# Router logits of a soft mixture of experts as three fp32r products, with the low half of the turned tokens subtracted on VectorE

## Chip, cores and metric

One core of one Trainium2 chip runs the whole kernel. The metric is the device time of one execution in microseconds (us). Times are given as the median of several runs; the profile is that of one further execution, whose own time stands beside it. Engines are named as the profile names them: PE is TensorE's matmul stream, PEld its weight loads, DVE is VectorE, ACT is ScalarE, POOL is GpSimd, SP is SyncE.

## The reference

Two transformer blocks run on 8 sequences of 512 tokens with 128 features. The first adds a causal attention and a soft mixture of experts to its input, the second a differential attention and a top-2 mixture. The change lies in the soft mixture of the first block, whose core is this (8 experts of 64 slots make 512 slots):

```python
xn = rmsnorm(x, norm_gamma)
sn = rmsnorm(slot_embeds, slot_norm_gamma)
logits = jnp.einsum('bnd,esd->bnes', xn, sn)
dispatch = jax.nn.softmax(logits, axis=1)
b, n, e, s = logits.shape
combine = jax.nn.softmax(logits.reshape(b, n, e * s), axis=-1)
slots = jnp.einsum('bnd,bnes->besd', xn, dispatch)
```

For each sequence the logits are a 512 x 512 matrix with an inner length of 128. It is needed twice: softmax over slots for a token (combine) and softmax over tokens for a slot (dispatch).

## The kernel before

The program is a chain of stages, each with its own streams on five engines that are tied by semaphores. Stage A projects queries, keys and values. Stage C, which the change touches, makes the soft mixture's logits, both softmaxes and the slots, one sequence ("batch") after another. Expert networks, the causal attention, the second block and the top-2 mixture follow.

In stage C the work of a batch is cut into items. Their times in `c_item_times()` set one common order; every engine walks that order and skips the items that are not its own. `C_ROUNDS` sorts the items of two batches into one pass of a hardware loop that runs 4 times, with the items that are due early (the first ones of the next batch) moved to the pass before; a prologue runs the early items once. The items of batch b are:

- `g`: DVE normalises four 128-token tiles (four instructions at L1047) and multiplies by gamma (L1051) into `xg[:, b]`. `xg` has two buffers, so `g` of batch b+2 first waits for `s` of batch b (the semaphore `C_slots_psum`).
- `x`: PE turns `xg` with four transposes (L1785), and ACT copies the 128 x 512 result from its bank into `xgT` (L1500).
- `l` 0 to 7: PE makes one 128 x 512 block of logits (L1796), tokens by slots for u = 0 to 3 and slots by tokens for u = 4 to 7; DVE takes the negated row maximum (L1055); ACT takes the exponential with its row sum (L1512). `l` 0 waits for `xgT`.
- `c` 4 to 7: DVE inverts the row sum (L1059) and scales the row (L1060).
- `u` 0 to 7: PE turns the block back (four transposes, L1785). ACT copies u = 0 to 3 into `comb` (L1505), DVE copies u = 4 to 7 into `disp` (L1067).
- `s`: PE weighs the tokens into slots with four matmuls of `xg` by `disp` (L1801), after the DVE copy of u = 7; ACT copies the result (L1516).

In the profile a float32 matmul of PE is two MATMUL rows, so an `l` is two rows and `s` is eight. The banks of the turned blocks (`x` and `u`) rotate over three, those of the logits over four. Ahead of the stage, `snT` (the slots' embeddings, turned) is made once, by four transposes and an ACT copy (L1479). The eight sequences need 64 `l`; the early items of the last pass add four more, whose results nobody uses.

Of the kernel before, what the change touches and what calls it, by code (L numbers as in the profile page):

```python
# [5 lines left out]
ALU = mybir.AluOpType  # L6
# [219 lines left out]
def c_item_times():  # L226

    for b in range(2):
        t0 = 8 * b
        yield t0 - 4.0, ("g", b, 0)
        yield t0 - 2.3, ("x", b, 0)
        for u in range(8):
            yield t0 + u, ("l", b, u)
            if u >= 4:
                yield t0 + u + 1.8, ("c", b, u)
            yield t0 + u + (2.4 if u < 4 else 3.1), ("u", b, u)
        yield t0 + 11.4, ("s", b, 0)  # L240
# [3 lines left out]
    "g": lambda x: x[0] == "g", "turn": lambda x: x[0] in "xu", "l": lambda x: x[0] == "l",  # L244
# [110 lines left out]
def build(nc, x_in, wqkv_in, wo_in, bo_in, qlnw_in, qlnb_in, klnw_in, klnb_in, gam_in, sgam_in, slots_in,  # L355
# [3 lines left out]
    with ctx:  # L359
# [61 lines left out]
        snT = C("snT", [P, ES])  # L421
# [3 lines left out]
        xgT = C("xgT", [P, 2, T])  # L425
# [6 lines left out]
        b1, b2 = C("b1", [P, EXP * NJ]), C("b2", [P, EXP])  # L432
        hT = C("hT", [P, NJ, 512])
# [11 lines left out]
        C_lg, C_mx, C_ex, C_sc = sem("C_logits"), sem("C_max"), sem("C_exp"), sem("C_scaled")  # L445
        C_sp, C_ss2 = sem("C_slots_psum"), sem("C_slots_sbuf")
# [514 lines left out]
        def _(dve):  # L961
# [68 lines left out]

            def dve_round_c(it, first):
                skips = {"g": Skip(C_ROUNDS, dve, C_xg, "g"), "l": Skip(C_ROUNDS, dve, C_mx, "l"),
                         "c": Skip(C_ROUNDS, dve, C_sc, "c"), "u": Skip(C_ROUNDS, dve, C_td, "td")} if first else None
                for item in C_ROUNDS.order:
# [7 lines left out]
                    if kind == "g":  # L1042
# [9 lines left out]
                        dve.sem_inc(C_xg, 1)  # L1052
                    elif kind == "l":
# [383 lines left out]
        def _(act):  # L1437
# [41 lines left out]
            a.copy(snT[:], bank[0][:]).then_inc(C_sns, 1)  # L1479
# [239 lines left out]
        def _(pe):  # L1719
# [33 lines left out]
            pe.wait_ge(C_sns, 1)  # L1753
            pe.wait_ge(A_qs, TILES)

            def pe_round_c(it, first):
                skips = {"turn": Skip(C_ROUNDS, pe, C_tp, "turn"), "l": Skip(C_ROUNDS, pe, C_lg, "l"),
                         "s": Skip(C_ROUNDS, pe, C_sp, "s")} if first else None
                for item in C_ROUNDS.order:
# [412 lines left out]
```

## Time and profile before

| | |
|---|---|
| time before, median of 3 runs | 1215.93 us (1215.04 to 1216.56) |
| the profiled execution's own time | 1215.04 us |
| its span, first to last instruction | 1213.3 us |
| mean granted clock of TensorE | 0.899 of full speed |
| busy time of PE, PEld, DVE, ACT, POOL | 982.0, 637.4, 720.8, 624.5, 572.3 us |
| stage C, from `g` of the first batch to the last transposes | about 42.9 to 178.7 us of the span |

All moments are microseconds from the start of the span. A row of a timeline gives the start, the duration, and in brackets how long the engine stood idle before and what released it. Rows of one operation back to back overlap a little: a row's duration is longer than the step from its start to the next start, and it is the step that adds up.

### The profile page before, as it was taken

What the parts mean: (1) busy time and instruction counts of PE and PEld (TensorE: products, weight loads), DVE (VectorE), ACT (ScalarE), POOL (GpSimd) and SP (SyncE); (2) the same over time, 40 slices, a digit from 0 to 9 for tenths busy, and PEclk for the clock granted to TensorE, in tenths of its full rate; (3) what the DMA queues carried; (4) which work ended last, traced back from release to release, by engine and by line L of the source; (5) the groups of instructions that cost most, each with busy time, mean ns of one, the idle gap of its engine ahead of it and who ended that gap; (6) DMA issues with size and microseconds to landing.
All of it is one profiled execution on the core that took longest, in us unless ns stands there. A gap on an engine that the chain in (4) does not pass through costs nothing.

```text
span 1213.3 us, 20812 instructions
## 1 busy us (share of the span) xinstructions
PE 982.0 (81%) x6564; PEld 637.4 (53%) x6564; DVE 720.8 (59%) x1527; ACT 624.5 (51%) x1158; POOL 572.3 (47%) x641
## 2 busy tenths in 40 slices
PE   7699989988998998999995757677966658887890
PEld 4355544476554555555552524445644347876780
DVE  6677781036776776677773689987544542343244
ACT  6555554414876776777774433347644433222320
POOL 3300009262665666666322288962255525566561
PEclk9899999999999999999998877789877858888895
DMA  4011111352101011011000970001010012112108
GB/s 128 13 58 69 69 70 52 121 169 75 28 20 28 20 26 28 19 28 27 19 18 21 153 168 0 1 1 35 17 40 31 19 55 71 55 60 74 54 16 220
DMA packets 67229, 66.01 MB, mean 54 GB/s; under 512 B 6562, under 2 KB 60268, under 8 KB 65104
## 3 DMA queue, kind: packets, MB, share of 16 engines
q1 hardware_dynamic: 56784, 55.64, 17.3%
q0 software_dynamic: 4608, 6.64, 1.7%
q10 hardware_dynamic: 5760, 2.70, 0.9%
q8 instruction: 48, 0.79, 0.3%
q14 instruction: 29, 0.24, 0.1%
HBM read 29.94 MB, written 29.51 MB: 49 GB/s over the span
## 4 chain that ended last, share of the span: by engine, by line
PE 41%; DVE 15%; issue 6%; another core or an unknown queue 4%; ACT 4%; POOL 2%; DMA 1%; ACTq 1%; SPq 0%; DVEq 0%; POOLq 0%
PE banks L2113 6%; PE banks L1912 6%; PE banks L2121 5%; PE banks L1884 5%; PE banks L1898 5%; PE banks L1938 3%; PE banks L2062 2%; PE banks L1886 2%; DVE B_mneg L1109 2%; DVE D_ao L1262 2%; PE banks L2043 2%; PE banks L1951 1%; DVE D_gun L1257 1%; DVE D_dmx L1215 1%
## 5 line engine op out<-in xcount | busy, mean ns | idle before, releaser
L1109 DVE TENSOR_REDUCE B_mneg<-banks 128x2 f32<-128x256 f32 (+3 forms) x256 | 208.5, 824 | 79.8 <-PE banks L1886 71.3
L1562 ACT ACTIVATE B_pt<-banks 128x1024 f32<-128x1024 f32 (+3 forms) x256 | 178.7, 708 | 75.1 <-PE banks L1898 70.9
L774 POOL TENSOR_SCALAR_AFFINE_SELECT B_pt<-B_pt 128x512 f32<-128x512 f32 x128 | 81.2, 635 | 173.7 <-ACT B_pt L1562 164.7
L1884 PE MATMUL banks<-B_kp,B_qt 128*128 128x384 bf16 (+3 forms) x512 | 126.7, 301 | 1.8 <-DVE B_mneg L1109 0.7
L954 POOL DMA_INDIRECT y_dram<-F_yo,F_ide x80 | 80.7, 1009 | 93.5 <-DVE F_yo L1417 70.7
L1898 PE MATMUL banks<-B_qt,B_kp 128*128 128x256 bf16 (+3 forms) x512 | 112.9, 304 | 10.4 <-issue 5.5
L1706 ACT ACTIVATE F_gh<-banks 128x512 f32<-128x512 f32 (+1 forms) x96 | 47.7, 527 | 117.2 <-PE banks L2113 65.3
L913 POOL DMA_INDIRECT rows_dram<-F_xs,F_rowi x64 | 63.6, 994 | 88.5 <-DVE F_xs L1293 51.2
L1886 PE MATMUL banks<-B_mask_q,B_identb 128*128 128x128 bf16 x512 | 102.2, 220 | 0.0
L1912 PE MATMUL banks<-B_pt,B_vp 128*32 128x512 f32 (+3 forms) x1024 | 96.4, 448 | 1.5 <-ACT B_ot L1568 0.7
L1553 ACT COPY B_qt<-banks 128x1024 bf16<-128x1024 bf16 x64 | 64.6, 1009 | 25.8 <-PE banks L1938 24.9
L2121 PE MATMUL banks<-F_gw,F_gh 128*128 128x128 f32 x640 | 76.5, 277 | 0.0
L2121 PEld LDWEIGHTS banks<-F_gw,F_gh 128*128 128x128 f32 x640 | 75.7, 195 | 1.2
L2043 PE MATMUL banks<-D_qk 128*128 128x512 f32 x128 | 74.6, 669 | 0.0
L1417 DVE TENSOR_TENSOR F_yo<-banks,F_she 128x512 f32<-128x512 f32 (+1 forms) x24 | 14.5, 603 | 101.2 <-PE banks L2121 86.5
L1884 PEld LDWEIGHTS banks<-B_kp,B_qt 128*128 128x128 bf16 x512 | 50.1, 98 | 35.7 <-DVE B_mneg L1109 7.3
L1215 DVE TENSOR_REDUCE D_dmx<-banks 128x1 f32<-128x512 f32 x64 | 43.9, 685 | 40.3 <-remote 22.5
L1512 ACT ACTIVATE C_ec<-banks,C_nmax 128x512 f32<-128x512 f32 x68 | 47.0, 697 | 38.2 <-DVE C_nmax L1055 36.6
L1633 ACT ACTIVATE D_pr<-banks,D_dmx 128x512 f32<-128x512 f32 x64 | 44.2, 690 | 43.0 <-DVE D_dmx L1215 40.5
L2062 PE MATMUL banks<-D_vt,D_dfT 128*128 128x128 f32 x256 | 44.3, 327 | 26.9 <-ACT D_dfT L1641 16.6
L2113 PE MATMUL banks<-F_xh,F_w1h 128*128 128x512 f32 (+1 forms) x96 | 44.0, 459 | 26.9 <-issue 20.4
L899 POOL TENSOR_TENSOR D_prodv<-D_gex,D_q 128x64 f32<-128x64 f32 (+7 forms) x64 | 60.7, 987 | 10.2 <-ACT D_gex L1679 10.2
(269 smaller groups left out, 2234.0 us busy)
## 6 DMA issues: line engine op xcount, KB each, us to landing
comb_dram<-C_comb SPq DMA_DIRECT2D x8, 1024.0 KB, 3.8
C_cst<-comb_dram SPq DMA_DIRECT2D x8, 1024.0 KB, 5.0
B_kp<-B_kt SPq DMA_DIRECT2D x64, 128.0 KB, 2.4
rows_dram<-D_zeros SPq DMA_DIRECT2D x8, 650.0 KB, 17.2
F_xe<-rows_dram SPq DMA_DIRECT2D x8, 650.0 KB, 3.9
C_w<-w_in SPq DMA_DIRECT2D x16, 256.0 KB, 2.8
y_dram<-D_zeros SPq DMA_DIRECT2D x2, 2048.0 KB, 18.0
F_gw<-mw_in SPq DMA_DIRECT2D x16, 256.0 KB
```

The costliest lines, as they stand in the source:

```text
L774: g.affine_select(out=w, in_=w, compare_op=ALU.is_ge, fill=0.0, base=0, pattern=[[0, G], [1, P]], channel_multiplier=-1).then_inc(B_md, 1)
L954: pool.indirect_dma_start(out=y_dram[:, :], out_offset=bass.IndirectOffsetOnAxis(ap=ide[:, par, m:m + 1], axis=0), in_=yo[:, par, m, :], i ...
L1109: v.tensor_reduce(mneg[:, g % 2, qt, 2 * hp:2 * hp + 2], banks2[pair_of_banks(item)][:, :, 0:(qt + 1) * P], X, ALU.max, negate=True).then_ ...
L1562: a.activation(pt[:, 2 * hp:2 * hp + 2, PT_AT[kt]:PT_AT[kt] + w], banks2[pair_of_banks(item)][:, :, 0:w], ACT.Exp).then_inc(B_ex, 1)
L1884: t_.matmul(dst, qt1[:, g % 2, hp, qt * P:(qt + 1) * P], kp[:, g % NG, hp, h, 0:(qt + 1) * P], start=True, stop=False)
L1886: ins = t_.matmul(banks2[ring][:, h, qt * P:(qt + 1) * P], identb[:], mask_q[:], start=False, stop=True)
L1898: ins = t_.matmul(dst, kp[:, g % NG, hp, h, kt * P:(kt + 1) * P], qt2[:, g % 2, hp, kt * P:T], start=True, stop=True)
L1912: ins = t_.matmul(bank[7][SL * r:SL * r + SL, kt * P:T], vp[:, g // NG, kt, SL * h:SL * h + SL], pt[:, r, PT_AT[kt]:PT_AT[kt] + T - kt * P ...
L2043: t_.matmul(bank[2 + (n - 1) % 3][:], qk[:, b % 2, h, t * P:(t + 1) * P], qk[:, b % 2, 2 + h, :], start=True, stop=True).then_inc(D_sf, 1)
L2062: ins = t_.matmul(bank[0][:, t * D:(t + 1) * D], dfT[:, t % 2, m * P:(m + 1) * P], vt[:, b % 2, m, :], start=(m == 0), stop=(m == NT - 1))
L2113: ins = t_.matmul(bank[m][:, 0:n * P], w_[:, e, m * P:(m + 1) * P], x_[:, e, n0 * P:(n0 + n) * P], start=(i == 0), stop=(i == 2))
L2121: ins = t_.matmul(bank[4 + alt][:, t * D:(t + 1) * D], gh[:, alt, m, t * P:(t + 1) * P], gw2[:, e, m, :], start=(m == 0), stop=(m == NJ - 1))
```

## The change

Each float32 product of the logits becomes three products in fp32r (TensorE's one-pass format of four bytes). Both operands are split into a high part, which is the value rounded to fp32r, and a low part, which is the rest, again in fp32r: high by high, high by low, low by high, added in one bank.

- ACT's copy of the turned tokens now rounds and writes `xgh` (it was `xgT`), and that of the turned slots writes `snh`.
- DVE has a new item `xl` for each batch: it subtracts `xgh` from the same bank and writes `xgl`. Once, ahead of the stage, it makes `snl` likewise.
- `l` 0 of a batch waits for `xl` (semaphore `C_xgT_low`) instead of the ACT copy, and so does the next use of the bank of `x`.
- In the table of times `g` moves from -4.0 to -4.5, `x` from -2.3 to -3.2, and `xl` stands at -2.6.
- `snl` and `xgl` lie in memory that the expert stage uses later.

```diff
     for b in range(2):
         t0 = 8 * b
-        yield t0 - 4.0, ("g", b, 0)
-        yield t0 - 2.3, ("x", b, 0)
+        yield t0 - 4.5, ("g", b, 0)
+        yield t0 - 3.2, ("x", b, 0)
+        yield t0 - 2.6, ("xl", b, 0)
...
+            dve.wait_ge(C_sns, 1)
+            v.tensor_tensor(snl[:], bank[0][:], snh[:].bitcast(F32), ALU.subtract).then_inc(C_snl, 1)
+
             def dve_round_c(it, first):
...
+                    elif kind == "xl":
+                        wait(C_ta, "ta", "x", b, 0)
+                        turned = bank[C_TURN_BANKS[C_ROUNDS.streams["turn"].index(("x", b, 0)) % 3]]
+                        v.tensor_tensor(xgl[:, b, :], turned[:], xgh[:, b, :].bitcast(F32), ALU.subtract).then_inc(C_xl, 1)
...
-            a.copy(snT[:], bank[0][:]).then_inc(C_sns, 1)
+            a.copy(snh[:], bank[0][:]).then_inc(C_sns, 1)
...
-                            a.copy(xgT[:, b, :], src).then_inc(C_ta, 1)
+                            a.copy(xgh[:, b, :], src).then_inc(C_ta, 1)
...
-            pe.wait_ge(C_sns, 1)
+            pe.wait_ge(C_snl, 1)
...
-                        if before:
+                        if before and before[0] == "x":
+                            pe.wait_ge(C_xl, C_ROUNDS.value("xl", it, ("xl", *before[1:]), earlier))
+                        elif before:
...
                         if u == 0:
-                            wait(C_ta, "ta", "x", b, 0)
+                            wait(C_xl, "xl", "xl", b, 0)
                         k = (u % 4) * P
-                        left, right = (xgT[:, b, k:k + P], snT[:]) if u < 4 else (snT[:, k:k + P], xgT[:, b, :])
-                        t_.matmul(bank[2 + u % 4][:], left, right, start=True, stop=True).then_inc(C_lg, 1)
+                        if u < 4:
+                            (lh, ll), (rh, rl) = (xgh[:, b, k:k + P], xgl[:, b, k:k + P]), (snh[:], snl[:])
+                        else:
+                            (lh, ll), (rh, rl) = (snh[:, k:k + P], snl[:, k:k + P]), (xgh[:, b, :], xgl[:, b, :])
+                        t_.matmul(bank[2 + u % 4][:], lh, rh, start=True, stop=False)
+                        t_.matmul(bank[2 + u % 4][:], lh, rl, start=False, stop=False)
+                        t_.matmul(bank[2 + u % 4][:], ll, rh, start=False, stop=True).then_inc(C_lg, 1)
```

The table moves instructions on three engines. On DVE, right behind `g` of the coming batch, these rows stood before (maxima of `l` 4 and `l` 5, then `c` 4, the maximum of `l` 6, `c` 5):

```order
L1055 TENSOR_REDUCE C_nmax<-banks 128x1
L1041 REGISTER_ALU
L1055 TENSOR_REDUCE C_nmax<-banks 128x1
L1059 RECIPROCAL C_ersum<-C_esum 128x1
L52 REGISTER_ALU
L1060 TENSOR_SCALAR C_ec<-C_ec,C_ersum 128x512
L1041 REGISTER_ALU
L1055 TENSOR_REDUCE C_nmax<-banks 128x1
L1059 RECIPROCAL C_ersum<-C_esum 128x1
```

And these stand there now (line numbers are those of the changed kernel):

```order
L1068 TENSOR_REDUCE C_nmax<-banks 128x1
L1050 REGISTER_ALU
L1068 TENSOR_REDUCE C_nmax<-banks 128x1
L1050 REGISTER_ALU
L1065 TENSOR_TENSOR C_xg_l<-banks,C_xg_h 128x512
L1072 RECIPROCAL C_ersum<-C_esum 128x1
L52 REGISTER_ALU
L1073 TENSOR_SCALAR C_ec<-C_ec,C_ersum 128x512
L1050 REGISTER_ALU
L1068 TENSOR_REDUCE C_nmax<-banks 128x1
L1072 RECIPROCAL C_ersum<-C_esum 128x1
```

The subtraction `xl` has come between the maximum of `l` 5 and `c` 4; `g` itself stands where it stood. On PE, right behind `s`, the order before was `u` 1, `l` 4, `u` 2, `l` 5, `u` 3, `x`, then `l` 6 and 7:

```order
L1785 MATMUL banks<-ident,C_ec 128x128 x4
L1796 MATMUL banks<-C_xgT,C_snT 128x512
L1766 REGISTER_ALU
L1785 MATMUL banks<-ident,C_ec 128x128 x4
L1796 MATMUL banks<-C_xgT,C_snT 128x512
L1772 REGISTER_ALU
L1766 REGISTER_ALU
L1785 MATMUL banks<-ident,C_ec 128x128 x4
L1772 REGISTER_ALU
L1766 REGISTER_ALU
L1785 MATMUL banks<-ident,C_xg 128x128 x4
L1796 MATMUL banks<-C_xgT,C_snT 128x512 x2
```

Now it is `u` 1, `l` 4, `u` 2, `x`, `l` 5, and `u` 3 after these rows:

```order
L1802 MATMUL banks<-ident,C_ec 128x128 x4
L1816 MATMUL banks<-C_xg_h,C_sn_h 128x512
L1817 MATMUL banks<-C_xg_l,C_sn_h 128x512
L1818 MATMUL banks<-C_xg_h,C_sn_l 128x512
L1779 REGISTER_ALU
L1802 MATMUL banks<-ident,C_ec 128x128 x4
L1789 REGISTER_ALU
L1779 REGISTER_ALU
L1802 MATMUL banks<-ident,C_xg 128x128 x4
L1816 MATMUL banks<-C_xg_h,C_sn_h 128x512
L1817 MATMUL banks<-C_xg_l,C_sn_h 128x512
L1818 MATMUL banks<-C_xg_h,C_sn_l 128x512
```

The transposes of `x` now stand ahead of `l` 5 and `u` 3. On ACT the order before was exponential of `l` 4, copy of `u` 2, exponential of `l` 5, copy of `u` 3, copy of `x`:

```order
L1512 ACTIVATE C_ec,C_esum<-banks,C_nmax 128x512
L1495 REGISTER_ALU
L1505 COPY C_comb<-banks 128x4x128
L1495 REGISTER_ALU
L1512 ACTIVATE C_ec,C_esum<-banks,C_nmax 128x512
L1495 REGISTER_ALU
L1505 COPY C_comb<-banks 128x4x128
L1495 REGISTER_ALU
L1500 COPY C_xgT<-banks 128x512
```

Now the copy of `x` stands third:

```order
L1525 ACTIVATE C_ec,C_esum<-banks,C_nmax 128x512
L1508 REGISTER_ALU
L1518 COPY C_comb<-banks 128x4x128
L1508 REGISTER_ALU
L1513 CAST C_xg_h<-banks 128x512
L1508 REGISTER_ALU
L1525 ACTIVATE C_ec,C_esum<-banks,C_nmax 128x512
L1508 REGISTER_ALU
L1518 COPY C_comb<-banks 128x4x128
```

It has moved up two places, ahead of the exponential of `l` 5 and the copy of `u` 3.

## Rows read from the trace of the kernel before

**Rows 1.** The page's busy times of the whole execution.
```profile
PE 982.0 (81%) x6564; PEld 637.4 (53%) x6564; DVE 720.8 (59%) x1527; ACT 624.5 (51%) x1158; POOL 572.3 (47%) x641
```

**Rows 2.** Busy times of one batch's period, by windows: stretch, length, PE, PEld, DVE, ACT, POOL, PEclk.
```profile
100.61:116.16 15.55, 14.77 (x63) 8.10 (x62) 11.44 (x25) 8.82 (x23) 0.00 (x0) 1.00 0.16 67
```

**Rows 3.** Timeline of DVE over the same period.
```profile
100.61 1.15 DVE L1047 TENSOR_SCALAR C_xc<-x,st,C_xf 128x128 f32 x4 [3.55 <-PE banks L1801]
101.80 0.69 DVE L1051 TENSOR_TENSOR C_xg<-C_xc,C_gam 128x512 f32<-128x512 f32 x1
102.71 1.29 DVE L1055 TENSOR_REDUCE C_nmax<-banks 128x1 f32<-128x512 f32 x2 [0.22 <-DVE C_xg L1051]
104.25 0.16 DVE L1059 RECIPROCAL C_ersum<-C_esum 128x1 f32<-128x1 f32 x1 [0.24 <-ACT C_ec L1512]
...
104.84 0.69 DVE L1055 TENSOR_REDUCE C_nmax<-banks 128x1 f32<-128x512 f32 x1
...
111.41 0.68 DVE L1067 COPY C_disp<-banks 128x512 f32<-128x512 f32 x1
...
116.16 1.15 DVE L1047 TENSOR_SCALAR C_xc<-x,st,C_xf 128x128 f32 x4 [3.47 <-PE banks L1801]
```

**Rows 4.** Timeline of PE over the same period.
```profile
100.57 1.02 PE L1796 MATMUL banks<-C_xgT,C_snT 128*128 128x512 f32 x2
101.43 0.60 PE L1785 MATMUL banks<-ident,C_ec 128*128 128x128 f32 x4
...
112.15 3.70 PE L1801 MATMUL banks<-C_disp,C_xg 128*128 128x512 f32 x8 [0.31 <-DVE C_disp L1067]
115.69 0.60 PE L1785 MATMUL banks<-ident,C_ec 128*128 128x128 f32 x4
```

**Rows 5.** Timeline of ACT over the same period.
```profile
103.44 0.69 ACT L1512 ACTIVATE C_ec<-banks,C_nmax 128x512 f32<-128x512 f32 x1 [1.95 <-DVE C_nmax L1055]
...
104.11 0.58 ACT L1505 COPY C_comb<-banks 128x512 f32<-128x512 f32 x1
104.58 0.70 ACT L1512 ACTIVATE C_ec<-banks,C_nmax 128x512 f32<-128x512 f32 x1
...
105.72 0.61 ACT L1500 COPY C_xgT<-banks 128x512 f32<-128x512 f32 x1
```

**Rows 6.** Instructions of line L1500: count, shortest, median and longest ns, first and last start.
```profile
L1500 ACT COPY C_xgT<-banks x9: 585/613/615, 46.0 to 168.3; 128x512 f32<-128x512 f32 x9
```

**Rows 7.** Groups of DVE instructions in the top-2 mixture, 990 to 1180 us.
```profile
L1399 DVE TENSOR_SCALAR F_xeT<-banks,D_lnc 128x512 f32<-128x512 f32 x17 | 13.8, 810 | 10.7 <-PE banks L2099 9.1 <-remote 0.9 <-DVE D_drs L1381 0.4
L1409 DVE TENSOR_TENSOR F_xl<-F_xeT,F_xh 128x512 fp32r<-128x512 f32 x17 | 11.9, 699 | 0.6
L1417 DVE TENSOR_TENSOR F_yo<-banks,F_she 128x512 f32<-128x512 f32 x16 | 11.1, 692 | 86.3 <-PE banks L2121 85.6
```

**Rows 8.** Timeline of PE in the top-2 mixture, at fp32r products of 512 columns.
```profile
1018.19 0.39 PE L2113 MATMUL banks<-F_xh,F_w1l 128*128 128x512 f32 x1
...
1020.50 0.39 PE L2113 MATMUL banks<-F_xl,F_w1h 128*128 128x512 f32 x1
```

**Rows 9.** Start of stage C: timeline of DVE.
```profile
42.87 1.12 DVE L1047 TENSOR_SCALAR C_xc<-x,st,C_xf 128x128 f32<-128x128 f32 x4
...
53.02 0.69 DVE L1055 TENSOR_REDUCE C_nmax<-banks 128x1 f32<-128x512 f32 x1 [0.61 <-PE banks L1796]
```

**Rows 10.** Start of stage C: timeline of PE.
```profile
46.62 5.07 PE L1796 MATMUL banks<-C_snT,C_xgT 128*128 128x512 f32 x6 [0.67 <-ACT C_xgT L1500]
51.53 0.60 PE L1785 MATMUL banks<-ident,C_ec 128*128 128x128 f32 x4
```

**Rows 11.** Two windows of the second block, columns as in group 2.
```profile
690.00:700.00 10.00, 7.26 (x37) 5.45 (x35) 8.67 (x14) 6.95 (x12) 6.40 (x6) 1.00 1.25 154
800.00:810.00 10.00, 7.66 (x30) 4.96 (x30) 9.13 (x23) 3.40 (x8) 8.08 (x9) 0.73 0.00 1
```

**Rows 12.** Timeline of PE in those two windows.
```profile
693.67 0.63 PE L1991 MATMUL banks<-ident,D_ly 128*128 128x128 f32 x4 [1.79 <-DVE D_ly L1195]
...
800.95 1.09 PE L2014 MATMUL banks<-ident,D_ao 128*128 128x128 f32 x4 [4.38 <-DVE D_ao L1262]
```

More of the change, by code:

```diff
@@ L243 @@
 C_ROUNDS = Rounds(c_item_times(), 3.45, 2, 16, {
-    "g": lambda x: x[0] == "g", "turn": lambda x: x[0] in "xu", "l": lambda x: x[0] == "l",
+    "g": lambda x: x[0] == "g", "xl": lambda x: x[0] == "xl", "turn": lambda x: x[0] in ("x", "u"), "l": lambda x: x[0] == "l",
     "c": lambda x: x[0] == "c", "s": lambda x: x[0] == "s",
@@ L420, in build @@
         sns = C("sns", [P, 4, 3])
-        snT = C("snT", [P, ES])
+        snh = C("sn_h", [P, ES], F32R)
         xf = C("xf", [P, TILES + 2 * NT])
@@ L424, in build @@
         xg = C("xg", [P, 2, NT, D])
-        xgT = C("xgT", [P, 2, T])
+        xgh = C("xg_h", [P, 2, T], F32R)
         nmax = C("nmax", [P, 4])
@@ L432, in build @@
         b1, b2 = C("b1", [P, EXP * NJ]), C("b2", [P, EXP])
+        memC1 = ctx.enter_context(ExitStack())
+        snl = sb("C_sn_l", [P, ES], F32R, at=memC1)
+        xgl = sb("C_xg_l", [P, 2, T], F32R, at=memC1)
+        memC1.close()
         hT = C("hT", [P, NJ, 512])
@@ L445, in build @@
         C_lg, C_mx, C_ex, C_sc = sem("C_logits"), sem("C_max"), sem("C_exp"), sem("C_scaled")
+        C_xl, C_snl = sem("C_xgT_low"), sem("C_snT_low")
         C_sp, C_ss2 = sem("C_slots_psum"), sem("C_slots_sbuf")
@@ L1029, in _ @@
                 n += 1
+            dve.wait_ge(C_sns, 1)
+            v.tensor_tensor(snl[:], bank[0][:], snh[:].bitcast(F32), ALU.subtract).then_inc(C_snl, 1)
             def dve_round_c(it, first):
-                skips = {"g": Skip(C_ROUNDS, dve, C_xg, "g"), "l": Skip(C_ROUNDS, dve, C_mx, "l"),
+                skips = {"xl": Skip(C_ROUNDS, dve, C_xl, "xl"), "g": Skip(C_ROUNDS, dve, C_xg, "g"), "l": Skip(C_ROUNDS, dve, C_mx, "l"),
                          "c": Skip(C_ROUNDS, dve, C_sc, "c"), "u": Skip(C_ROUNDS, dve, C_td, "td")} if first else None
@@ L1490, in act_round_c @@
                     ahead = item in C_ROUNDS.early
-                    if kind in "gc" or (kind == "u" and u >= 4) or (first and not ahead):
+                    if kind in ("g", "c", "xl") or (kind == "u" and u >= 4) or (first and not ahead):
                         continue
@@ L1766, in wait @@
                         pe.wait_ge(sem_, C_ROUNDS.passed(stream, it, ahead, *what))
+                    if kind == "xl":
+                        continue
                     if kind in "xu":
                         before, earlier = C_ROUNDS.place_before("turn", item, 3, first)
-                        if before:
+                        if before and before[0] == "x":
+                            pe.wait_ge(C_xl, C_ROUNDS.value("xl", it, ("xl", *before[1:]), earlier))
+                        elif before:
                             by_act = before in C_ROUNDS.streams["ta"]
```

## The prediction, made before the changed kernel ran

> **What bounds it now.** The page's busy times [rows 1] put PE first, at 81% of the span, and the windows of one batch of stage C put it at 14.77 us of 15.55 [rows 2]. Read alone, that says: shorten PE's logits and the stage shortens. But a busy share does not say which engine the others wait for at the end of a period, so the timelines of DVE, PE and ACT over one batch come next.
>
> On DVE [rows 3] `g` starts at 100.61 after 3.55 us of standing idle for PE's `s`. From there DVE never rests: `g` to 102.49, two maxima, `c` 4 at 104.25 (0.24 us of waiting for the exponential, the only gap of note), then maxima, scalings and copies in steps of 0.6 us, until the copy of `u` 7 starts at 111.41. PE's `s` waits for that copy: its row has 0.31 us of idle time released by DVE [rows 4]. `s` runs from 112.15 to 115.69, 3.54 us, and at 116.16 DVE starts the next `g`. So a batch is one closed loop: DVE's list from `g` to the copy of `u` 7 and the signal, 11.54 us (100.61 to 112.15); `s`, 3.54; the signal back, 0.47. Together 15.55. PE's other work runs beside DVE's list. That PE has little rest does not make it the bound: all of its remaining work fits into DVE's 11.54 us, and ahead of `s` it waits for DVE.
>
> **What the change takes off PE.** An `l` costs 0.86 us now (100.57 to 101.43) [rows 4]. Ten steps of fp32r products of 512 columns take 2.31 us at a full clock (1018.19 to 1020.50) [rows 8], so three cost 0.69. That is 0.17 us less for each of 68 `l`, 11.6 us of PE's time in all. None of it is in the loop above: `s` keeps its float32 matmuls, and DVE's list is not shorter for it. I cost it at nothing inside the loop; the cover is DVE's list.
>
> **What it puts into the loop.** Two things, both on DVE between the maximum of `l` 5 and `c` 4.
>
> First the subtraction. The nearest row is a multiplication of a 128x512 block from a bank by a block in SBUF, 692 ns; the subtraction that writes fp32r from SBUF takes 699 [rows 7], so the rounding format adds nothing of note. In a row of like instructions such a one costs 0.60 (two maxima take 1.29 from first start to last end, so the second starts 0.60 after the first) [rows 3]. I take 0.60. The bounds are 0.60 and 0.81, the dearest 128x512 row that reads a bank [rows 7].
>
> Second the wait ahead of it, since DVE takes its list in order. `xl` needs ACT's rounded copy of `x`, that needs PE's transposes, and those need `g`, which ends at 102.49 as before.
> - PE: `u` 1, `l` 4 and `u` 2 are done by then; `x` starts at 102.5 to 102.7 and takes 0.4 to 0.6 (four transposes [rows 4]). `l` 5 now stands behind it: 0.69 more, done at about 103.8 to 104.0. So the maximum of `l` 5, which had its input long before, starts at about 104.0 and ends at 104.6 to 104.7.
> - ACT: the exponential of `l` 4 at 103.44, the copy of `u` 2 at 104.11, and at 104.58, where the exponential of `l` 5 stood, the copy of `x`: 0.61 us, done at 105.19 [rows 5]. It is ACT's list, not PE, that sets this end.
> - DVE: `xl` starts at 105.24, after about 0.6 us of idle time, and `c` 4 0.60 later, at 105.84. Before it started at 104.25. The loop is longer by 1.59 us.
>
> What is behind it moves as a block. `c` 5 needs the exponential of `l` 5, which ACT now makes at 105.05 to 105.8; `c` 5 stands at 107.0 and finds it done. PE has `l` 6 by 104.9 and `l` 7 by 105.6, ahead of their maxima at 106.4 and 107.6. `u` 4 waits for `c` 4 as before, and each later `u` finds its scaled row earlier than its copy's turn on DVE. So the copy of `u` 7 starts at about 113.0, `s` at 113.74, and a batch takes 17.15 us. PE now rests some 4 us a batch instead of 0.8.
>
> Bounds of the 1.59: if ACT's copy were there when the maximum of `l` 5 ends, `c` 4 would start at 105.17, 0.92 later than now. If `xl` takes 0.81 and `c` 4 waits for its whole end, `c` 4 starts near 106.1, 1.9 later.
>
> **How often.** ACT copied `x` nine times [rows 6]: once in the prologue and eight times in the loop, each with an `xl` now. 8 x 1.59 = 12.7 us (bounds 7.4 and 15.2).
>
> **The start of the stage.** `g` of batch 0 starts at 42.87 straight behind DVE's previous work [rows 9]; `snl` stands ahead of it now, 0.60 us. ACT's copy is followed by `xl`, 0.65 with the signal. So the first `l` starts about 1.3 us later than 46.62. Three `l` then took 4.91 us (46.62 to 51.53), 1.64 each [rows 10] where one takes 0.86 later: PE has just stood idle, and its clock is at half for most of them. At half clock three fp32r products are about 1.38 us against 1.72, so each gives 0.3 back, and the fourth 0.17: about 0.9 over the four `l` up to the maximum at 53.02 [rows 9]. Net +0.4; bounds -0.3 and +1.3, by how much later the clock rises. What follows the stage moves along unchanged.
>
> **Sum.** 12.7 + 0.4 = 13.1 us. The profiled execution took 1215.04, 0.89 below the median of 1215.93; on the median the sum is 1229.0.
>
> **The clock, weighed.** The change trades PE's rests for many short ones, none over 1 us by the schedule above. In the second block PE kept its full clock in ten microseconds with 7.26 us busy and a rest of 1.79 [rows 11, 12]; at 7.66 busy with a rest of 4.38 the mean was 0.73. So I keep the clock at 1.00.
> The Trainium skill ("TensorE: Matmul & The Clock Gate", A second HAM failure mode: psum-queue depth-cycling) says that PE stopping briefly but often between groups of matmuls, as it cycles through banks, can make its clock swing between its two levels, 1.2 and 2.4 GHz; that speaks against this change. By that rule the sum would gain what rival C below gives; by the rows it gains nothing.
>
> **Rivals.**
> - A, faster: PE is the bound after all. Then the 11.6 us come off, less the prologue: about 1204.7. For it: PE's 14.77 of 15.55 [rows 2]. Against: `s` waits for DVE's copy, and DVE has no gap from `g` to there. It decides if DVE's list has at least 1.59 us of slack to `s`; the rows show 0.24.
> - B, slower by less: the wait ahead of `xl` vanishes, because ACT reaches `x` sooner, and only the subtraction counts. 8 x 0.60 + 0.4 = 5.2: 1221.1. Against: ACT's exponential of `l` 4 waits for DVE's maximum [rows 5], and `g` has not moved.
> - C, much slower: the clock falls to half in each batch. `s` alone takes 3.54 more, 8 x 3.54 = 28 us on top: about 1257. Against: the rows on the clock above.
> - D, no change: DVE's gap is filled by work that waits elsewhere, so the loop stays at 15.55. For it only that DVE idles 3.55 us a batch ahead of `g`. But that idle time is `s` itself, which DVE cannot start before its own copy. 1216.
>
> **Chances.** Forecast 0.74, B 0.10, A 0.08, C 0.04, D 0.04. The forecast's own range is 7.4 - 0.3 to 15.2 + 1.3 us: 1223.0 to 1232.4. To leave out no more than 2 in 10, the range takes in B: 1220 to 1233. A measurement of this kernel can tell about 0.2% (2.4 us) from no change; faster beyond that is A, 0.08; within it D, 0.04; slower the rest, 0.88.
>
> **What would show it.** In the profile after: one `xl` row of about 0.69 us per batch on DVE, with some 0.6 us of idle time ahead of it released by ACT's copy; DVE's `g` still waiting some 3.5 us for `s`; a period of 17.1 us; `s` waiting for DVE's copy; PE's busy time in the stage down, its clock at 1.00. It is wrong if the period is below 15.5 (PE was the bound), if `xl` finds its input ready (B), or if PE's clock drops inside the stage (C).

## The result, and the profile after

The changed kernel takes 1233.18 us in the median of 8 runs (1229.39 to 1237.56), the kernel before 1216.24 in 8 runs of the same set; the ratio is 1.0142, with a 95% interval of 1.0124 to 1.0161. The forecast was 1229.0 with a range of 1220 to 1233: the direction held, the size was 4.2 us short, and the measured median lies 0.2 us above the range. The profiled execution took 1237.56, the slowest of the eight and 4.4 us above their median, against 1215.04 before.

(One reading aid for all numbers below: medians are of all runs of a kernel, while a ratio leaves out runs more than 1.5% above the kernel's fastest.)

First the busy times of the whole execution and of one batch of stage C, as in [rows 1, 2] (columns as there).

```profile
PE 977.4 (79%) x6632; PEld 647.1 (52%) x6632; DVE 732.5 (59%) x1537; ACT 626.0 (51%) x1158; POOL 571.8 (46%) x641
```
```profile
106.67:123.78 17.11, 14.16 (x71) 9.23 (x70) 12.13 (x26) 8.99 (x23) 0.00 (x0) 1.00 0.15 61
```

PE has less to do per batch (14.77 before, 14.16 now), DVE more (11.44, now 12.13), the clock is at 1.00, and the period is 17.11 where it was 15.55. The timeline of DVE over that period answers to [rows 3].

```profile
106.67 1.15 DVE L1056 TENSOR_SCALAR C_xc<-x,st,C_xf 128x128 f32 x4 [3.55 <-PE banks L1823]
...
110.06 0.69 DVE L1068 TENSOR_REDUCE C_nmax<-banks 128x1 f32<-128x512 f32 x1 [0.60 <-PE banks L1818]
111.27 0.69 DVE L1065 TENSOR_TENSOR C_xg_l<-banks,C_xg_h 128x512 fp32r<-128x512 f32 x1 [0.52 <-ACT C_xg_h L1513]
111.88 0.15 DVE L1072 RECIPROCAL C_ersum<-C_esum 128x1 f32<-128x1 f32 x1
...
119.03 0.68 DVE L1080 COPY C_disp<-banks 128x512 f32<-128x512 f32 x1
...
123.78 1.15 DVE L1056 TENSOR_SCALAR C_xc<-x,st,C_xf 128x128 f32 x4 [3.47 <-PE banks L1823]
```

The row to read is the subtraction at 111.27: 0.52 us of idle time ahead of it, released by ACT's copy, then 0.61 to the next start. Ahead of it the maximum of `l` 5 waits 0.60 for PE. So `c` 4 starts 5.21 us after `g` (106.67 to 111.88) where it was 3.64 (100.61 to 104.25): 1.57 more, and everything behind it follows as a block. At the end DVE still stands idle for `s`, 3.47 us. On PE and ACT, against [rows 4, 5]:

```profile
108.67 0.66 PE L1802 MATMUL banks<-ident,C_xg 128*128 128x128 f32 x4 [0.74 <-DVEq L1061]
...
112.61 0.66 PE L1802 MATMUL banks<-ident,C_ec 128*128 128x128 f32 x4 [0.74 <-DVE C_ec L1073]
113.02 0.47 PE L1816 MATMUL banks<-C_sn_h,C_xg_h 128*128 128x512 f32 x1
113.33 0.39 PE L1817 MATMUL banks<-C_sn_l,C_xg_h 128*128 128x512 f32 x1
...
113.80 0.66 PE L1802 MATMUL banks<-ident,C_ec 128*128 128x128 f32 x4
...
119.77 3.70 PE L1823 MATMUL banks<-C_disp,C_xg 128*128 128x512 f32 x8 [0.60 <-DVE C_disp L1080]
```
```profile
109.50 0.69 ACT L1525 ACTIVATE C_ec<-banks,C_nmax 128x512 f32<-128x512 f32 x1 [1.95 <-DVE C_nmax L1068]
...
110.64 0.60 ACT L1513 CAST C_xg_h<-banks 128x512 fp32r<-128x512 f32 x1
```

`s` waits for DVE's copy as before, now 0.60. ACT comes to the copy of `x` behind the exponential of `l` 4, as its list has it. The nine copies of [rows 6] are nine here too, eight of them waited for by the subtraction, 4.5 us in all:

```profile
L1513 ACT CAST C_xg_h<-banks x9: 585/597/600, 48.0 to 179.4; 128x512 fp32r<-128x512 f32 x9
...
  DVE C_xg_l L1065: 4.5, 8
```

At the start of the stage, against [rows 9], DVE runs so:

```profile
43.32 0.42 DVE L979 TENSOR_REDUCE rst<-sqA 128x32 f32<-128x256 f32 x1 [0.15 <-POOL sqA L743]
43.65 0.68 DVE L1038 TENSOR_TENSOR C_sn_l<-banks,C_sn_h 128x512 fp32r<-128x512 f32 x1
44.86 1.11 DVE L1056 TENSOR_SCALAR C_xc<-x,st,C_xf 128x128 f32<-128x128 f32 x4 [0.52 <-PEq L139]
...
48.58 0.69 DVE L1065 TENSOR_TENSOR C_xg_l<-banks,C_xg_h 128x512 fp32r<-128x512 f32 x1 [1.88 <-ACTq L139]
...
55.01 1.11 DVE L1056 TENSOR_SCALAR C_xc<-x,st,C_xf 128x128 f32 x4
```

The same two marks in the kernel before, the last sum of stage A and the loop's first `g`:

```profile
42.45 0.42 DVE L973 TENSOR_REDUCE rst<-sqA 128x32 f32<-128x256 f32 x1 [0.15 <-POOL sqA L737]
...
53.63 1.11 DVE L1047 TENSOR_SCALAR C_xc<-x,st,C_xf 128x128 f32 x4
```

Between them are 11.69 us here (43.32 to 55.01), against 11.18 before (42.45 to 53.63). Behind the subtraction of `snl` DVE stands idle for 0.52 us that the forecast does not have. The release comes from PE's sequencer: PE now waits for `snl` before it enters the stage, and only there does it count the `s` that the first `g` waits for.

The last product of `s` starts 13.9 us later than before (177.8, now 191.7), 0.9 of it because stage A ended later in this execution (42.45, now 43.32). That leaves 13.0 for the stage, where the forecast has 13.1. The profiled execution ended 22.5 us later, so most of the excess arose behind the stage, in code that the change does not touch. Where, the experiments had to show.

### The profile page after: what moved, and what is told of

Same layout as the page of the kernel before. It is cut to its first block, busy times and chain, and to the rows that moved or that the text cites. A ratio compares the mean times of both kernels' runs of the same rounds, so it can differ in the third digit from the quotient of the medians.

```text
span 1235.8 us, 20968 instructions
## 1 busy us (share of the span) xinstructions
PE 977.4 (79%) x6632; PEld 647.1 (52%) x6632; DVE 732.5 (59%) x1537; ACT 626.0 (51%) x1158; POOL 571.8 (46%) x641
## 3 DMA queue, kind: packets, MB, share of 16 engines
q0 software_dynamic: 4608, 6.64, 1.7%
## 4 chain that ended last, share of the span: by engine, by line
PE 39%; DVE 17%; issue 6%; another core or an unknown queue 5%; ACT 3%; POOL 2%; DMA 1%; ACTq 1%; SPq 0%; DVEq 0%; POOLq 0%
PE banks L2135 6%; PE banks L1934 5%; PE banks L2143 5%; PE banks L1906 5%; PE banks L1920 5%; PE banks L1960 3%; PE banks L2065 2%; DVE B_mneg L1122 2%; PE banks L1908 2%; DVE D_dmx L1228 2%; DVE D_pr L1238 2%; DVE D_ao L1275 2%; PE banks L1973 1%; DVE D_gun L1270 1%
## 5 line engine op out<-in xcount | busy, mean ns | idle before, releaser
L2065 PE MATMUL banks<-D_qk 128*128 128x512 f32 x128 | 77.7, 695 | 0.0
```

The lines of the kernel that those rows point to most:

```text
L2065: t_.matmul(bank[2 + (n - 1) % 3][:], qk[:, b % 2, h, t * P:(t + 1) * P], qk[:, b % 2, 2 + h, :], start=True, stop=True).then_inc(D_sf, 1)
```

## Experiments

Three theories. **S**: the stage costs what was forecast, and the rest is how the later blocks happen to fall out in one execution or another. **F**: the new code costs more than its rows say. **L**: being started later costs the later blocks time, always. On stage C itself: **K**, a rest of PE costs its clock.

Two blocks behind the stage are followed: the second attention block (first start of the products of queries and keys, L2006 before, to the first product of the top-2 mixture, L2113) and the mixture itself (to the last start of L2121). "Last s" is the last start of an `s` product against the first profile of the kernel before; the period is the mean of seven: the distance from the first to the last start of that line, less 3.1 us for the eight products of one `s`, divided by seven.

| kernel | period | last s | second block | mixture | execution | its median less that of before | ratio (95%) |
|---|---|---|---|---|---|---|---|
| before | 15.63 | 0 | 300.7 | 182.9 | 1215.04 | | |
| before_2 | 15.61 | -0.5 | 304.3 | 177.8 | 1214.58 | 3.0 | 1.0024 (0.9998 to 1.0050) |
| after | 17.20 | 13.9 | 307.5 | 186.7 | 1237.56 | 16.9 | 1.0142 (1.0124 to 1.0161) |
| after_again | 17.20 | 13.5 | 300.6 | 176.8 | 1221.91 | 10.7 | 1.0031 (0.9979 to 1.0084) |
| after_3 | 17.19 | 13.3 | 303.8 | 185.9 | 1234.15 | 13.2 | 1.0079 (1.0040 to 1.0117) |
| pad_1_6 | 16.80 | 9.0 | 306.7 | 184.2 | 1231.61 | 9.4 | 1.0079 (1.0043 to 1.0114) |
| pad_2_2 | 17.37 | 14.2 | 306.2 | 184.1 | 1234.34 | 16.1 | 1.0141 (1.0102 to 1.0179) |
| order_only | 16.19 | 5.1 | 311.4 | 182.1 | 1230.86 | 7.3 | 1.0076 (1.0039 to 1.0113) |
| xl_late | 17.13 | 13.1 | 307.2 | 185.4 | 1235.07 | 13.4 | 1.0099 (1.0063 to 1.0136) |
| xl_warm | 16.23 | 5.7 | 304.6 | 186.0 | 1226.06 | 2.6 | 1.0015 (0.9979 to 1.0051) |
| no_xl | 15.63 | -1.3 | 300.6 | 186.2 | 1217.65 | 0.4 | 0.9991 (0.9958 to 1.0025) |
| r_before | 14.39 | -8.2 | 306.0 | 181.4 | 1206.08 | -9.0 | 0.9934 (0.9907 to 0.9960) |
| r_after | 14.69 | -3.5 | 303.7 | 182.4 | 1211.91 | -2.9 | 0.9976 (0.9935 to 1.0017) |

Each set of times has its own runs of the kernel before, and the two last columns compare within a set: its median was 1216.24 (after), 1222.25 and 1222.09 (the sets on one chip: after_again, pad_1_6, order_only, xl_late; after_3, pad_2_2, before_2) and 1216.35 (another chip: xl_warm, no_xl, r_before, r_after).

**The changed kernel again (after_again, after_3), and the kernel before again (before_2).** Nothing is edited.

> The changed kernel unchanged, timed again, for a second profile of it. What is asked is where the 4 us over the forecast of 13.1 arise. Theory S (the stage costs what was forecast, and the rest arises in later, unchanged blocks, in ties between engines that fall one way or the other): the period of stage C is again 17.2 us, the last slots product again starts 13 to 14 us later than before, but the distance between that point and the end differs between this profile and the first by 2 us or more, and the multiplication of DVE at L1238 that took 5.54 us is short (0.75) or long from one execution to the next. Theory F (the changed stage costs more than forecast, always): the distance from the last slots product to the end is the same in both profiles, within 0.5 us. Median 1232 to 1234 by both.

> The changed kernel unchanged, a third profile of it and a third set of times. Theory S: stage C again ends 13.5 to 14 us later than in the first profile of the kernel before (period 17.2), while the blocks behind it differ by several us from the first two profiles; the difference of the medians to the kernel before lies at 13.5 and not at the 17.2 of the first set, within what the sets scatter (3 us). Theory L (being started 13.5 us later costs the later blocks some 3.5 us each time): 17 again.

> The kernel before unchanged, a second profile of it. Theory S: stage C as in the first profile within 0.5 us, the later blocks (the second attention block and the experts behind it) different by several us, so that the difference between two single profiles says little on what the change costs behind stage C. If the later blocks repeat within 1 us, the first profile of the changed kernel showed a true loss there.

The period repeats within 0.01 us and the last `s` within 0.6. Behind it nothing repeats: two executions of the same changed kernel differ by 15.7 us (1237.56 and 1221.91), 6.9 of them in the second block and 9.9 in the mixture. The two profiles of the kernel before differ there by 3.6 and 5.1, with opposite signs, so that they end together. This is what S says of single executions. The kernel before ran from 1207.97 to 1229.65 in the 32 runs of one of these sets, where the first set of times had shown 1214.29 to 1218.37. Over after_again and after_3 together the medians differ by 11.6 us (24 runs of the changed kernel, 67 of the one before). The ratio of after_again alone cannot be told from 1; that of after_3 can.

One place in the second block shows how two executions part. DVE, POOL and PE of the first profile of the changed kernel:

```profile
760.57 5.54 DVE L1238 SCALAR_TENSOR_TENSOR D_pr<-D_pr,D_dco 128x512 f32<-128x512 f32 x1
```
```profile
759.06 1.69 POOL L885 TENSOR_TENSOR D_prod<-D_q 128x128 f32<-128x128 f32 x2
760.70 1.08 POOL L891 TENSOR_TENSOR D_sc<-D_sc,D_smx 128x512 f32<-128x512 f32 x1
761.73 3.84 POOL L885 TENSOR_TENSOR D_prod<-D_q 128x640 f32<-128x640 f32 x2
```
```profile
766.17 1.12 PE L2074 MATMUL banks<-ident,D_pr 128*128 128x128 f32 x4 [6.64 <-DVE D_pr L1238]
```

And the same instructions of the same kernel in the second profile:

```profile
761.45 0.75 DVE L1238 SCALAR_TENSOR_TENSOR D_pr<-D_pr,D_dco 128x512 f32<-128x512 f32 x1
```
```profile
759.93 1.68 POOL L885 TENSOR_TENSOR D_prod<-D_q 128x128 f32<-128x128 f32 x2
761.57 1.57 POOL L891 TENSOR_TENSOR D_sc<-D_sc,D_smx 128x512 f32<-128x512 f32 x1
763.10 3.85 POOL L885 TENSOR_TENSOR D_prod<-D_q 128x640 f32<-128x640 f32 x2
```
```profile
762.25 0.66 PE L2074 MATMUL banks<-ident,D_pr 128*128 128x128 f32 x4 [1.92 <-DVE D_pr L1238]
```

DVE's multiplication starts 0.13 us ahead of POOL's next one in the first and 0.12 in the second. In the first it ends only after POOL's run of three, 5.54 us later, and PE waits 6.64; in the second it takes 0.75, and it is POOL's instruction that is longer (1.57 against 1.08). The Trainium skill ("SBUF — State Buffer", Who interferes with whom) says that DVE and GpSimd share one pair of ports, held by the one that comes first for its whole instruction while the other stands still. The second pair of rows fits that rule; the first fits it only in part, as DVE stood through two further POOL instructions that started after its own. What decides is not shown: both times DVE starts 0.16 to 0.18 us before POOL's earlier row ends. Such a wait is rare, too: in the thirteen profiles this line runs 32 times each, its median is 0.75, and apart from this one row its longest is 1.74. So it lengthens the first profile of the changed kernel; nothing shows that it bears on the medians. That this place is the whole of the 6.9 us was not tried.

The mixture's length goes with the clock that it was granted. Windows of it in the kernel before, the first and the second profile of the changed kernel (columns as in [rows 2]):

```profile
998.70:1181.60 182.90, 156.00 (x1008) 138.68 (x1007) 65.24 (x113) 51.59 (x99) 105.38 (x113) 0.88 0.18 55
```
```profile
1017.20:1203.90 186.70, 157.33 (x1007) 138.82 (x1006) 64.23 (x112) 51.52 (x99) 105.57 (x112) 0.86 0.18 54
```
```profile
1011.10:1187.90 176.80, 153.45 (x1008) 135.78 (x1007) 64.25 (x112) 51.29 (x99) 106.70 (x113) 0.90 0.19 57
```

The work is the same, the mean clock is 0.88, 0.86 and 0.90, and the time goes the other way. Over all thirteen profiles this is a tendency only (pad_2_2 has 0.89 at 184.1 us, r_before 0.87 at 181.4), and no run shows the clock to be the cause.

**A plain delay (pad_1_6, pad_2_2).** The kernel before, with idle arithmetic on DVE behind the maximum of `l` 5; the second has three multiplications instead of two. (The block that they read is set to zero ahead of the stage, which the diff leaves out.)

```diff
+                        if u == 5:
+                            for n in range(2):
+                                v.tensor_tensor(hT[:, 1 + n, :], hT[:, 0, :], hT[:, 0, :], ALU.mult)
+                            v.tensor_scalar(hT[:, 3, :], hT[:, 0, :], 0.5, None, ALU.mult)
...
```

> The kernel before, with nothing of the change, and 1.6 us of idle arithmetic on DVE in each batch of stage C, behind the maximum of l 5 (two multiplications and one scaling of 128x512 blocks in rows that nothing reads). It lengthens DVE's list by what the change was forecast to add to it. Theory S (what counts is DVE's list alone, and the later blocks answer to being started later): period 17.2 us, median 1231 to 1235, like the changed kernel. Theory F (the three products, the rounded copies or the start of the stage cost the 4 us over the forecast): 8 x 1.6 = 12.8, 1228 to 1230. If PE were the bound and DVE's list had room: 1216 to 1219.

> The kernel before with 2.2 us of idle arithmetic on DVE in each batch, in place of 1.6 (three multiplications and one scaling). The run with 1.6 lengthened the period by 1.17, since 0.24 us of waiting for the exponential and a little at the start of the list were swallowed; so here 1.75 to 1.8 per batch, period 17.4, and the last slots product 13.5 to 14.5 us later than in the kernel before: a kernel without any of the change, whose stage C is as late as the changed kernel's. Theory S: its difference of medians is that of the changed kernel, 13 to 15. Theory F (something of the change itself costs the later blocks time): it stays 3 us or more below the changed kernel.

The 1.6 us lengthen the period by 1.17. DVE's rows of pad_1_6 tell why: `c` 4 has no wait ahead of it any more, so the idle time that stood there before was swallowed. It starts 4.85 us after `g` (86.92 to 91.77), 1.21 later than in the kernel before.

```profile
90.23 1.28 DVE L1060 TENSOR_TENSOR C_hT<-C_hT 128x512 f32<-128x512 f32 x2
91.43 0.42 DVE L1061 TENSOR_SCALAR C_hT<-C_hT 128x512 f32<-128x512 f32 x1
91.77 0.16 DVE L1064 RECIPROCAL C_ersum<-C_esum 128x1 f32<-128x1 f32 x1
```

The expected 17.2 was therefore wrong for 1.6. With 2.2 the stage is as late as in the changed kernel (14.2 against 13.9), without any of its code, and the medians differ by 16.1 (6 runs) where the changed kernel's three sets gave 16.9, 10.7 and 13.2. So F is not needed. This run alone does not tell S and L apart. Over the twelve comparisons of the table the median moved by what the last `s` moved, within 3.5 us and 0.6 above it on average. Worked out from the ratios instead, the same comparisons lie 9.7 us below (after_again) to 4.2 above, 0.2 below on average: the sets are too wide to settle a few us behind the stage.

**The two places of the table alone (order_only).**

```diff
-        yield t0 - 4.0, ("g", b, 0)
-        yield t0 - 2.3, ("x", b, 0)
+        yield t0 - 4.5, ("g", b, 0)
+        yield t0 - 3.2, ("x", b, 0)
```

> The kernel before with only the two changed places of the table: g and x of a batch earlier by 0.5 and 0.9, float32 products, no low part. Now l 5 stands behind x on PE. By the forecast's steps: x ends at about 103.0 on the old scale, l 5 takes 0.86 more, so the maximum of l 5 starts at about 104.0 where the old one ended at 103.8: 0.4 to 0.5 us per batch, 3.6 us in all, 1218 to 1221. If the wait in the changed kernel belongs to the low part alone, nothing: 1215 to 1217.

The period rises by 0.56 us, more than the 0.4 to 0.5 expected; the last `s` comes 5.1 us later and the median rises by 7.3, where 3.6 in all was expected. DVE's row of the maximum of `l` 5 shows the wait that the forecast described:

```profile
90.18 0.69 DVE L1055 TENSOR_REDUCE C_nmax<-banks 128x1 f32<-128x512 f32 x1 [0.75 <-PE banks L1796]
```

So of the 1.57 about a third comes from the order alone.

**PE's part alone (no_xl).** The three products read the high parts only; the low parts are left out. (The two tiles that they read are declared fp32r, which the diff leaves out.)

```diff
-                        t_.matmul(bank[2 + u % 4][:], left, right, start=True, stop=True).then_inc(C_lg, 1)
+                        t_.matmul(bank[2 + u % 4][:], left, right, start=True, stop=False)
+                        t_.matmul(bank[2 + u % 4][:], left, right, start=False, stop=False)
+                        t_.matmul(bank[2 + u % 4][:], left, right, start=False, stop=True).then_inc(C_lg, 1)
```

> PE's part of the change alone: the kernel before, its table untouched, with ScalarE's rounded copies and three fp32r products for each l, all three reading the high parts. The low parts and both subtractions are left out, so the logits are other ones. By the forecast's rows PE has 11.6 us less to do in the stage and DVE's list is what it was, so the period stays at 15.5 to 15.8 us and the last slots product starts within 1.5 us of the kernel before, if the clock holds; PE's longer rests are the doubt: if it falls in each batch, the period is 16.5 to 17.1. Rival A (PE is the bound): 14.2 us, 10 us earlier.

The period stays at 15.63: what PE is spared inside the loop buys nothing. DVE's `g` and PE's `s` one batch on:

```profile
99.35 1.15 DVE L1047 TENSOR_SCALAR C_xc<-x,st,C_xf 128x128 f32 x4 [3.55 <-PE banks L1803]
...
114.89 1.15 DVE L1047 TENSOR_SCALAR C_xc<-x,st,C_xf 128x128 f32 x4 [3.46 <-PE banks L1803]
```
```profile
110.89 3.70 PE L1803 MATMUL banks<-C_disp,C_xg 128*128 128x512 f32 x8 [0.59 <-DVE C_disp L1067]
```

Rival A falls with it. Only the start of the stage gains, where PE's `l` stand alone: from the last sum of stage A to the loop's first `g` are 10.23 us (42.14 to 52.37), against 11.18 and 11.01 in the two profiles of the kernel before.

**The subtraction late (xl_late), and the same with PE kept busy (xl_warm).**

```diff
-        yield t0 - 4.5, ("g", b, 0)
-        yield t0 - 3.2, ("x", b, 0)
-        yield t0 - 2.6, ("xl", b, 0)
+        yield t0 - 4.0, ("g", b, 0)
+        yield t0 - 2.3, ("x", b, 0)
+        yield t0 - 0.95, ("xl", b, 0)
```

> The changed kernel with g and x at their old places in the table and the subtraction of the low part late, between the copies and scalings behind l 7 (0.95 before the batch's first l instead of 2.6), so that ACT's copy is long there when DVE comes to it. All the arithmetic of the change stays. By the forecast's steps only the subtraction itself is left, 0.60 per batch, and 0.4 at the start: 5.2 us, 1221; with the later blocks adding as in theory S between 0 and 4 more, 1220 to 1225, period 16.2 us, and no idle time ahead of the subtraction. If the subtraction or the three products cost more than their rows (theory F), 1226 or more.

This expectation failed. The subtraction finds its input ready, as meant, and the period is still 17.13. PE's rows of one batch, and windows of it:

```profile
93.44 0.66 PE L1802 MATMUL banks<-ident,C_ec 128*128 128x128 f32 x4 [0.23 <-DVE C_ec L1073]
95.92 0.47 PE L1816 MATMUL banks<-C_sn_h,C_xg_h 128*128 128x512 f32 x1 [1.82 <-DVE C_xg_l L1065]
...
97.31 0.78 PE L1816 MATMUL banks<-C_sn_h,C_xg_h 128*128 128x512 f32 x1
```
```profile
89.00:93.00 4.00, 4.00 (x25) 3.22 (x24) 3.37 (x9) 1.99 (x5) 0.00 (x0) 1.00 0.00 0
...
97.00:101.00 4.00, 4.00 (x19) 3.38 (x18) 3.45 (x7) 1.56 (x4) 0.00 (x0) 0.60 0.16 66
```

The next batch's first `l` needs the late subtraction, and PE rests 1.82 us for it. Then the same product takes 0.78 where it took 0.47: the clock has gone from 2.4 GHz to 1.2, and the window's mean is 0.60. In the changed kernel it stays at 1.00; ahead of PE's rows there, in the batch shown, the rests are 0.74 at most. To see whether the rest is the cause, it was filled:

```diff
                         if u == 0:
+                            if not first:
+                                for _ in range(6):
+                                    t_.matmul(bank[2][:], snh[:, 0:P], snh[:], start=True, stop=True)
                             wait(C_xl, "xl", "xl", b, 0)
```

> The kernel with the late subtraction (the run before this one of the same design), plus six idle fp32r products on PE behind its wait for the bank and ahead of its wait for the subtraction, into the bank that the first l of the batch then overwrites. In the run without them PE rested 1.82 us there in each batch, its clock then stood at half for about 3.4 us, and the period was 17.1 us. Theory K (the rest costs the clock, and the half clock costs the gain): with the rest filled the granted clock stays at 1.00 through stage C, the period falls to 16.0 to 16.4 us, and the last slots product starts 6 to 8 us later than in the kernel before instead of 13.1. Rival (the late subtraction itself lengthens the loop, the clock is only a companion): the period stays at 17.0 or rises.

```profile
91.86 1.63 PE L1812 MATMUL banks<-C_sn_h 128*128 128x512 f32 x6
93.83 0.50 PE L1819 MATMUL banks<-C_sn_h,C_xg_h 128*128 128x512 f32 x1 [0.34 <-DVE C_xg_l L1065]
```
```profile
87.02:103.33 16.31, 15.10 (x76) 10.50 (x76) 12.02 (x27) 8.87 (x23) 0.00 (x0) 1.00 0.15 64
```

With six products that nobody reads the clock holds at 1.00 and the period is 16.23, 0.90 shorter; the last `s` moves from 13.1 to 5.7 us. K holds; the 5.7 lies a little below the 6 to 8 expected, and it is the forecast's rival B to within half a microsecond (8 x 0.60 + 0.4 = 5.2). The Trainium skill ("TensorE: Matmul & The Clock Gate", A second HAM failure mode: psum-queue depth-cycling) says that frequent short idle times of PE between groups of matmuls can make its clock swing. The clock of xl_late does swing once per batch, but behind one rest of 1.82 us; the changed kernel, with five short rests in the batch shown (0.43 to 0.74), is nearer to what the rule describes, and its clock stays at 1.00. A rest's length alone does not decide either: in the second block of the kernel before, a rest of 1.79 stands in ten microseconds at 1.00 [rows 11, 12].

**Other tables for the stage (r_before, r_after).** The loop of DVE's list, `s` and `g` is broken: `l` 4 stands ahead of `s` on PE, and `g` behind the scaling of `l` 4 on DVE. Shown for r_before, whose arithmetic is that of the kernel before; r_after is the changed kernel with a table of the same kind. Both tables move other items too, so that no single move is tried by itself.

```diff
+C_OF_BATCH = {"g": (-2.74,), "x": (-1.42,), "s": (11.66,),
+              "l": (1.18, 1.93, 2.13, 2.7, 3.47, 5.66, 7.31, 7.43),
+              "c": (4.32, 7.37, 8.64, 9.69),
+              "u": (3.15, 4.36, 4.52, 4.76, 6.45, 9.75, 10.01, 10.19)}
...
-C_ROUNDS = Rounds(c_item_times(), 3.45, 2, 16, {
+C_ROUNDS = Rounds(c_item_times(), 3.67, 2, 16, {
```

> The kernel before, float32 products, with another table for stage C: s later against the other batch's rows, so that l 4 stands ahead of it on PE, and g behind the scaling of l 4 on DVE, which then has three maxima and a scaling to do while s runs, instead of standing idle for 3.5 us; copies of u 5 to u 7 later. If the loop DVE's list, s, g is what sets the period, breaking it leaves PE's own work as the bound: 14.6 to 14.9 us a batch, and the stage ends 5 to 7 us earlier: 1216 on the scale of the kernel before becomes 1209 to 1212. If the 15.6 have another cause, no gain or a loss.

> The changed kernel with a table of the same kind: l 4 ahead of s on PE, g behind the scaling of l 4 on DVE, the subtraction of the low part behind the maximum of l 7. DVE has 12.0 us of work a batch and PE 13.0, neither in one closed loop. If the loop was what made the subtraction dear, the changed arithmetic is now free: period 14.4 to 14.8 us, stage ends 4 to 7 us earlier than in the kernel before, 1209 to 1213. PE rests 1.3 us a batch in two pieces under 0.8: if the clock falls over them, the period is 15.5 or more. If the subtraction and the copies cost the time themselves, 1222 or more.

r_before beats both kernels: ratio 0.9934 (0.9907 to 0.9960) to the kernel before. One batch takes 14.39 us and the last `s` comes 8.2 us earlier, both a little better than expected (14.6 to 14.9 and 5 to 7). PE has no rest left in a window of 17 us. DVE's wait of 3.5 us ahead of `g` has become two, 1.57 ahead of `c` 4 and 0.69 ahead of `g`:

```profile
87.00:104.00 17.00, 17.00 (x69) 9.19 (x68) 13.83 (x30) 11.17 (x27) 0.00 (x0) 1.00 0.29 123
```
```profile
97.25 0.16 DVE L1055 RECIPROCAL C_ersum<-C_esum 128x1 f32<-128x1 f32 x1 [1.57 <-ACT C_ec L1508]
...
98.62 1.15 DVE L1043 TENSOR_SCALAR C_xc<-x,st,C_xf 128x128 f32 x4 [0.69 <-PE banks L1797]
```

So the order was the dear part, not PE's products. With the changed arithmetic (r_after) the period is 14.69 and the clock holds at 1.00: 2.5 us less than in the changed kernel, 0.3 more than r_before. Here PE is down to 15.71 us of 17, and DVE waits in the same two places:

```profile
87.00:104.00 17.00, 15.71 (x85) 11.63 (x83) 14.10 (x32) 10.27 (x25) 0.00 (x0) 1.00 0.15 62
```
```profile
100.38 0.16 DVE L1067 RECIPROCAL C_ersum<-C_esum 128x1 f32<-128x1 f32 x1 [1.65 <-ACT C_ec L1520]
...
101.68 1.16 DVE L1051 TENSOR_SCALAR C_xc<-x,st,C_xf 128x128 f32 x4 [0.61 <-PE banks L1818]
```

Its stage ends 3.5 us earlier than in the kernel before, where 4 to 7 were expected; over the whole execution its ratio, 0.9976 (0.9935 to 1.0017), cannot be told from 1. Against r_before, its partner in table and set, the changed arithmetic still loses: the last `s` comes 4.7 us later, and the medians are 1213.47 and 1207.36. So breaking the loop makes it cheaper, not free.

## Why the prediction missed

- **What bounds the stage.** Right. The closed loop of DVE's list, `s` and `g` sets the period: sparing PE alone leaves the period as it was (no_xl), idle arithmetic on DVE alone lengthens it (pad_1_6, pad_2_2), and breaking the loop shortens it by 1.2 us a batch without touching any arithmetic (r_before, whose table moves other items as well).
- **PE's saving, costed at nothing.** The nothing was right, the size was not. An `l` was to cost 0.69 and costs 0.78 behind transposes (113.02 to 113.80), so it saves 0.08 there instead of 0.17. Per batch PE's busy time fell by 0.61 us (14.77 to 14.16), and it rests 2.95 us a batch, not some 4. The forecast took its three products from a row of like ones; the product just ahead of that row, behind transposes, took 0.32 to the next start in the kernel before already (1017.87 to 1018.19).
- **The loop's 1.59.** Right: `c` 4 comes 1.57 later, of which 0.61 is the subtraction, 0.52 the wait for ACT's copy and 0.69 the later maximum of `l` 5, less 0.25 of waiting ahead of `c` 4 that is gone. The period of 17.20 is 1.57 above 15.63. From the loop's first `g` to the last `s` the three profiles are 12.4 to 12.5 us longer (forecast 12.7).
- **The start of the stage, 0.4.** This term was mis-sized. From the last sum of stage A to the loop's first `g` are 11.18 and 11.01 us in the two profiles of the kernel before, and 11.69, 12.60 and 12.55 in the three of the changed one: 0.5 to 1.6 more, in two of three profiles beyond the term's upper bound of 1.3. The first `l` starts 1.8 us later against the last sum in all three (6.00 where it was 4.17), not 1.3: the wait of 0.52 behind `snl` is missing in the forecast. From there to the fourth maximum the first profile gives back 1.3 us, the other two 0.3 and 0.4, as their `l` run at half clock longer (6.40 before; 5.08, 5.99 and 5.93).
- **"What follows the stage moves along unchanged."** This step failed. Its starts move along, its length does not stay: in thirteen profiles the second block took 300.6 to 311.4 us and the mixture 176.8 to 186.7, with the same instructions. The last `s` came 13.3 to 13.9 later; the first set of times showed 16.9, the two later ones 10.7 and 13.2. The miss of 4.2 us is 0.3 from the median of the kernel before (1216.24 in this set, 1215.93 in the forecast's), 0.8 up to the last `s` of the profiled execution (13.9, forecast 13.1; stage A's later end is 0.9 of it) and 3.1 behind it. The range was made from the stage's unknown costs alone, with 4.0 us of room above the forecast, and the times of three runs within 1.5 us were taken for how well the rest repeats. Which side of the bound the set falls on was luck: its median lies 0.2 us outside, while as differences (a range of 4 to 17 us) 16.9, 10.7 and 13.2 all lie inside.
- **The clock.** Right for this kernel, 1.00 in the stage. Rival C was nearer than its 0.04 lets one think: with the subtraction moved by a few places the clock fell in the stage's batches (xl_late), though for part of each batch, not the whole.

What stays open: why the first set lies 3 us above what the stage costs. In its profiled execution, itself 4.4 us above the set's median, the second block is 6.8 us longer and the mixture 3.8 longer than in the first profile of the kernel before, with 2.2 won back between stage C and the second block; whether being 14 us later makes such an outcome likelier, the medians don't tell: over the twelve comparisons they lie 3.1 us below to 3.5 above what the last `s` moved, 0.6 above on average. Theory L would want some 3.5 in each late kernel. The five sets whose last `s` comes 13 us later or more (the changed kernel's three, pad_2_2, xl_late) show 3.0, -2.8, -0.1, 1.9 and 0.3, so it is not borne out, nor is a smaller share of it ruled out.

## What to carry to other kernels

An engine that is busy 95% of a stage need not be its bound: look for the closed loop, at the wait that ends last in each period, and take work off that loop or break it by reordering before making products cheaper. Forecast a stage and measure it by its own marks (the period, the last start of a line), since the whole execution can scatter by more than the stage's change. A step that makes PE wait once per period should be placed so that the rest stays short, or the rest filled: in xl_late the lost clock took 0.90 us a batch (17.13 against 16.23 in xl_warm), more than the 0.60 of the subtraction.

## What the runs showed of the hardware

- A rest of 1.82 us in each batch was followed by a stretch at half clock (the same product 0.78 instead of 0.47 us); rests of 0.74 and less in the changed kernel's loop were not. Elsewhere a rest of 1.79 stood in ten microseconds at full clock [rows 11, 12], so the length of one rest does not decide.
- One DVE multiplication of 128x512 took 0.75 us in one execution and 5.54 in another of the same kernel, beside three POOL instructions in a row, with its start 0.12 and 0.13 us ahead of POOL's next. It was the only one above 1.74 among 416 such rows.
- The first fp32r product behind transposes takes 0.31 us to the next start (113.02 to 113.33), the two behind it 0.23 to 0.24 each (113.33 to 113.80).
